# A loop over sequences written out on four engines of a transformer kernel

## The chip, the cores and the metric

The kernel runs on one core of one Trainium2 chip. The metric is the device time of one execution in microseconds (us); lower is better. Several executions are timed, and one more is profiled, which gives the trace that all rows below come from.

## The reference, cut to what matters

The whole program is two blocks on an input of 8 sequences of 256 tokens with 128 features: first a recurrent part (a spiking network that feeds a mixture of experts, then an LSTM), then a transformer of 6 layers over the LSTM's output. Only the transformer is touched here. Per layer it computes:

```python
for i in range(DEPTH):                                  # 6 layers
    x = attn_layer(shift_tokens(x), Wqkv[i], q_scale[i], k_scale[i], Wo[i]) + x
    x = ffn_layer(shift_tokens(x), ln_g[i], ln_b[i], W1[i], b1[i], W2[i], b2[i]) + x
...
# attn_layer: q, k, v of 16 heads of 64; q and k normalised to length one, scaled and rotated;
# attention in windows of 32 tokens that also see the window before; projection by Wo
# ffn_layer: layer norm, W1 to two halves a and gate, a * gelu(gate), W2
```

## The kernel before, in words

`transformer` (from L555) treats one layer of one sequence as one step `n`; there are NS = 6 layers x 8 sequences = 48 of them. Each step has four units `g` = 0 to 3, one for each group of four heads. Everything is fp32 and stays in SBUF; the residual stream of the eight sequences is one tile that appears in the rows as `hs`.

Each engine has its own list of work for a unit, `unit(n, g)`, written in the order in which that engine is to do it. The lists are software-pipelined: in unit (n, g) TensorE (PE) projects queries and keys of group g (L789, in two halves) and values (L804), transposes the normalised queries and keys of the group before (L826) and computes its scores (L877 adds the mask, L885 multiplies), transposes the probabilities of the group before that (L840), and multiplies probabilities by values (L863) and projects the output (L899) of the group three back. The feed-forward part of step n-2 or n-3 is put between: variance (L923) and down projection (L952) in g = 1, up projection (L915) in g = 2 and g = 3, mean (L944) in g = 3.

VectorE (DVE) does the rotation (`t_cosp` L1154, `t_sinp` L1155 and L1156, each for two halves), sums of squares (L1164, L1167, then `t_ss` L1169 over both), in g = 3 two copies of the next step's input to `t_xs` (L1131, L1132), the maxima and differences of the scores (`t_smax` L1190, `t_ssub` L1198), the inverse norms (L1180, L1182, `t_rn` L1184), the sums of the probabilities (`t_psm` L1204, `t_pinv` L1208) and the residuals (`hs` L1215, L1247). ScalarE (ACT) squares (`t_sq` L986, L990), copies results out of PSUM (`t_oT` L1038, `t_qT` L1012, `t_kT` L1017, `t_vn` L997, `t_pT` L1031, `t_fa`/`t_fg` L1050), and does the exponentials (`t_prob` L1024); at the end of unit g = 0 it computes the gelu, with a table load before and after it (L1085, L1086). GpSimd (POOL) adds the two rotation products (L1293), applies the inverse norms (`t_qkn` L1302), divides the probabilities (L1326), and multiplies in the feed-forward part (L1312, L1320).

The engines meet through semaphores that only count up. An instruction of step n waits for a count that depends on n, such as `4 * n + g`. `schedule(eng, unit)` (L672) runs the lists: steps 0 to 2 are written out in Python, steps 3 to 47 are a hardware loop (`eng.Fori(3, NS)`) whose body is one step of four units, and steps 48 to 50 are written out again and drain the pipeline. It is called once each for PE, ACT, DVE and POOL. In the written-out steps `n` is a Python number, and waits and addresses are constants of the instructions. In the loop `n` is a register: each engine computes the counts it waits for, and the addresses that depend on the sequence (`seq`, L687) or the layer (`lay` in `rotate`, `base` in `project`), with register instructions (ALU_OP and FUSED_REGOPS in the trace) ahead of the instruction that needs them, and ends the body with a compare and a branch at L678. Functions such as `has`, `live` and `loads` ask `whole(n)`, whether n is a Python number, and take the ends of the pipeline into account.

The sync engine (SP) does not use `schedule`. It has loops of its own for the copies that shift the values by a window (L732, L733) and for the loads of the next layer's weights.

Of the kernel before, what the change touches and what calls it, by code (L numbers as in the profile page):

```python
# [20 lines left out]
GROUPS, GH = 4, 4  # L21
QK = 2 * GH * HD
VC = GH * HD
GC = QK + VC
# [531 lines left out]
def transformer(nc, io, x, x1):  # L556
# [4 lines left out]
    with ctx:  # L561
# [6 lines left out]
        NS = LAYERS * B  # L568
# [83 lines left out]
        def whole(n):  # L652
            return isinstance(n, int)

        def live(n):

            return not whole(n) or 0 <= n < NS

        def has(n, g, back):

            return not whole(n) or 0 <= 4 * n + g - back < 4 * NS

        def loads(n, back):

            return (n - back) // B + 1 if whole(n) else (n + (B - back)) >> 3
# [6 lines left out]
        def schedule(eng, unit):  # L672


            for n in range(3):
                for g in range(GROUPS):
                    unit(n, g)
            with eng.Fori(3, NS) as n:  # L678
                for g in range(GROUPS):
                    unit(n, g)  # L680
            for n in range(NS, NS + 3):
                for g in range(GROUPS):
                    unit(n, g)

# [87 lines left out]
        def _(pe):  # L772
# [3 lines left out]
            def project(n, g):  # L776
                if g == 0:
                    pe.wait_ge(xs_ok, n + 1)
                    pe.wait_ge(in_w, 16 * loads(n, 0))
                base = g * GC if whole(n) else ((n >> 3) & 1) * (GROUPS * GC) + g * GC  # L780
                before = has(n, g, 1)
                for j in range(TILES):
                    if before and j == 0:
                        pe.wait_ge(sq_ok, (4 * n + g) * TILES)
                    if before and j == 1:
                        pe.wait_ge(rot_ok, (4 * n + g) * TILES)
                    if j == 1 and has(n, g, 3):
                        values_ready(n, g)
                    pe.matmul(p_qk[j][:], xs[:, j * 128:(j + 1) * 128], wqkv[:, bass.ds(base, QK)],  # L789
                              start=True, stop=True).then_inc(qk_mm, 1)  # L790

            def project_v(n, g):
                base = g * GC if whole(n) else ((n >> 3) & 1) * (GROUPS * GC) + g * GC
                before = has(n, g, 1)
                if before:
                    pe.wait_ge(v_ok, 4 * n + g)
                    if g == 3 and live(n - 2):
                        pe.wait_ge(up_ok, FCH * (n - 2) + 1)
                    if g == 0 and live(n - 3):
                        pe.wait_ge(up_ok, FCH * (n - 2))  # L800
                    if g == 2 and live(n - 3):
                        pe.wait_ge(ffn_ok, n - 2)
                for j in range(TILES):
                    last = pe.matmul(p_v[:, j * VC:(j + 1) * VC], xs[:, j * 128:(j + 1) * 128],  # L804
                                     wqkv[:, bass.ds(base + QK, VC)], start=True, stop=True)
                last.then_inc(v_mm, 1)
# [36 lines left out]
            def values_ready(n, g):  # L843
                u = 4 * n + g - 3
                pe.wait_ge(vp_ok[(g + 1) % GROUPS], 32 * n + 32 if g == 3 else 32 * n)
                if has(n, g, 4):
                    pe.wait_ge(oT_ok, u)
                pe.wait_ge(pT_ok, u + 1)
                pe.wait_ge(sub_ok, min(u + 2, 4 * NS) if whole(n) else u + 2)
# [105 lines left out]
            def unit(n, g):  # L955
                if has(n, g, 0):
                    project(n, g)
                if has(n, g, 3):
                    values(n, g)
                if has(n, g, 1):  # L960
                    turn(n, g)
                if has(n, g, 0):
                    project_v(n, g)
                if has(n, g, 1):
                    scores(n, g)
                if has(n, g, 2):
                    turn_probs(n, g)
                mean(n, g)
                if has(n, g, 3):
                    out_proj(n, g)  # L970
                feed_forward(n, g)
                down(n, g)

            schedule(pe, unit)

        @block.scalar
        def _(act):
# [110 lines left out]
            def unit(n, g):  # L1088
# [24 lines left out]
                variance(n, g)  # L1113

            schedule(act, unit)

        @block.vector
        def _(dve):
# [130 lines left out]
            def unit(n, g):  # L1249
# [24 lines left out]
                ffn_residual(n, g)  # L1274

            schedule(dve, unit)

            dve.wait_ge(ffn_ok, NS)
# [160 lines left out]
```

## Time and profile before

| what | us |
|---|---|
| median of 3 runs | 2465.15 (2464.92 to 2467.23) |
| the profiled execution, its own time | 2466.67 |
| its span, first to last instruction of the core | 2464.9 |
| first projection of the transformer (L789) | at 663.74 |
| steps 4 to 46, from one step to the next | 36.6 each |

The rows below are of four kinds. A row of the timeline begins with the start in us from the span's start and the duration; then come engine, line, operation, output<-input, shape, and how many instructions it merges; in brackets stands how long the engine had been idle before it and whose end released it ("issue": nothing that the profile shows). A row of the chain gives start, duration and the instruction to which that piece is put down, going backwards from the last one to what released it. A row of windows gives the busy time of each engine in a stretch. A row of a DMA queue gives packets, megabytes, and the time its packets took as a share of 16 engines over the stretch.

### The profile page before, as it was taken

The numbers are of one execution on the slowest core, as the hardware profiler recorded it, in microseconds if no ns is written. First come the engines' busy times: TensorE is split into PE (matmuls) and PEld (weight loads), VectorE is DVE, ScalarE is ACT, GpSimd is POOL, SyncE is SP. The second block draws the span as 40 slices with busy tenths as digits, with TensorE's granted clock in tenths as the row PEclk, the third lists the DMA queues.
The fourth block names the chain that finished last, engine by engine and source line by source line (L and its number), as shares of the span: only waits on it lengthen the run. The fifth ranks groups of instructions, "written<-read, shape, count | busy, mean of one in ns | idle before, by whom it ended". The sixth has DMA issues, their size and how long they took to land.

```text
span 2464.9 us, 101324 instructions
## 1 busy us (share of the span) xinstructions
PE 2179.1 (88%) x38761; PEld 1604.1 (65%) x38761; DVE 1949.2 (79%) x6272; ACT 1470.9 (60%) x3309; POOL 1279.2 (52%) x1346
## 2 busy tenths in 40 slices
PE   5888898887399999999999999999999999999995
PEld 3676677675266666666666666666666666666663
DVE  4666667665498888888888888888888888888883
ACT  1222223222167777777777777777777777777774
POOL 3000000000276676666666766666676667666662
PEclk9655555555599999999999999999999999999997
DMA  2000000000210001100011000110002100110000
GB/s 71 2 3 3 3 3 2 3 2 2 94 33 29 26 23 59 35 26 23 25 60 35 22 26 26 56 35 26 26 22 66 29 26 22 35 35 26 23 26 22
DMA packets 44966, 68.49 MB, mean 28 GB/s; under 512 B 14805, under 2 KB 22669, under 8 KB 43665
## 3 DMA queue, kind: packets, MB, share of 16 engines
q1 hardware_dynamic: 43648, 65.42, 8.7%
q8 instruction: 95, 1.56, 0.3%
q10 hardware_dynamic: 1168, 1.06, 0.1%
q14 instruction: 55, 0.44, 0.1%
HBM read 21.37 MB, written 1.05 MB: 9 GB/s over the span
## 4 chain that ended last, share of the span: by engine, by line
PE 24%; DVE 23%; issue 13%; ACT 10%; DVEq 2%; POOL 1%; ACTq 0%; SPq 0%; DMA 0%; POOLq 0%
PE p_b L899 3%; PE p_qk L789 3%; DVE t_cosp L1154 3%; PE p_so L885 3%; DVE t_sinp L1156 3%; DVE t_ss L1167 3%; PE p_v L952 3%; DVE t_smax L1190 3%; DVE t_psm L1204 3%; ACT L1086 2%; PE p_t L840 2%; PE p_so L863 2%; PE p_v L915 2%; PE p_v L804 2%; DVE t_sinp L1155 2%
## 5 line engine op out<-in xcount | busy, mean ns | idle before, releaser
L1302 POOL TENSOR_TENSOR t_qkn<-t_cosp,t_rn 128x512 f32<-128x512 f32 x384 | 392.2, 1042 | 419.5 <-DVE t_rn L1184 419.5
L1293 POOL TENSOR_TENSOR t_cosp<-t_cosp,t_sinp 128x512 f32<-128x512 f32 x384 | 493.2, 1287 | 138.1 <-DVE t_sinp L1156 138.1
L789 PE MATMUL p_qk<-t_wqkv,t_xs 128*128 (+1 forms) x768 | 384.1, 604 | 34.2 <-DMA t_wqkv<-in_wqkv 17.4
L538 POOL TENSOR_TENSOR hs<-h,halves 128x8 f32 (+1 forms) x256 | 53.5, 209 | 552.0 <-DVE h L434 552.0
L1154 DVE TENSOR_TENSOR t_cosp<-p_qk,t_tab 128x512 f32<-128x512 f32 x384 | 263.2, 685 | 81.7 <-ACT t_sq L986 58.1
L288 PEld LDWEIGHTS p_gates<-hp,whp 128*128 128x128 bf16 x6144 | 197.5, 105 | 160.7 <-DVE hp L432 121.0
L288 PE MATMUL p_gates<-hp,whp 128*128 128x8 bf16 x6144 | 211.4, 169 | 93.8 <-DVE hp L432 81.8
L863 PEld LDWEIGHTS p_so<-t_pT,t_vp 64*64 64x64 f32 x6144 | 162.8, 134 | 144.4 <-issue 144.4
L789 PEld LDWEIGHTS p_qk<-t_wqkv,t_xs 128*128 128x128 f32 x768 | 138.3, 190 | 167.1 <-issue 153.9
L331 ACT ACTIVATE th<-p_gates 128x32 f32<-128x32 f32 x256 | 50.6, 198 | 297.9 <-PE p_gates L288 297.9
L1326 POOL TENSOR_TENSOR t_prob<-t_prob,t_pinv 128x512 f32<-128x512 f32 x192 | 208.6, 1087 | 5.4 <-DVE t_pinv L1208 5.4
L899 PE MATMUL p_b<-t_oT,t_wo 128*128 128x256 f32 x768 | 198.1, 380 | 2.1 <-issue 2.1
L804 PE MATMUL p_v<-t_wqkv,t_xs 128*128 (+1 forms) x768 | 199.3, 382 | 0.0
L863 PE MATMUL p_so<-t_pT,t_vp 64*64 64x32 f32 x6144 | 195.5, 222 | 0.0
L863 PE MATMUL p_so<-t_pT,t_vn 64*64 64x32 f32 x6144 | 191.5, 219 | 0.0
L986 ACT ACTIVATE t_sq<-p_qk 128x512 f32<-128x512 f32 x192 | 114.7, 597 | 108.7 <-PE p_qk L789 102.0
L1204 DVE TENSOR_REDUCE t_psm<-t_prob 128x8 f32<-128x512 f32 x192 | 131.4, 684 | 58.5 <-ACT t_prob L1024 58.5
L1024 ACT ACTIVATE t_prob<-t_ssub 128x512 f32<-128x512 f32 x192 | 121.2, 631 | 90.7 <-DVE t_ssub L1198 90.7
L885 PE MATMUL p_so<-t_kT,t_qT 64*32 64x64 f32 x12288 | 165.2, 225 | 0.0
L863 PEld LDWEIGHTS p_so<-t_pT,t_vn 64*64 64x64 f32 x6144 | 163.9, 135 | 0.0
L885 PEld LDWEIGHTS p_so<-t_kT,t_qT 64*32 64x32 f32 x12288 | 134.1, 105 | 40.6 <-issue 40.6
L1038 ACT ACTIVATE t_oT<-p_so 128x512 f32<-128x512 f32 x192 | 114.9, 599 | 76.2 <-PE p_so L863 76.2
(176 smaller groups left out, 5302.2 us busy)
## 6 DMA issues: line engine op xcount, KB each, us to landing
t_vp<-t_vn SPq DMA_DIRECT2D x192, 192.0 KB, 2.4
t_wqkv<-in_wqkv SPq DMA_DIRECT2D x6, 1536.0 KB, 7.2
t_vp<-t_vn SPq DMA_DIRECT2D x192, 32.0 KB, 2.0
t_wo<-in_wo SPq DMA_DIRECT2D x6, 512.0 KB, 3.7
t_w<-in_w SPq DMA_DIRECT2D x6, 342.0 KB, 3.0
w<-in_e_w SPq DMA_DIRECT2D x2, 1024.0 KB
t_w<-in_w SPq DMA_DIRECT2D x6, 171.0 KB
xT<-in_xT SPq DMA_DIRECT2D x4, 256.0 KB, 5.9
```

What stands on the lines that cost most here:

```text
L288: last = pe.matmul(p_gates[j // SG][:, col:col + B], whp[:, w, g * 128:(g + 1) * 128], hp[:, k, :], start=False, stop=(k == 2), skip_group ...
L789: pe.matmul(p_qk[j][:], xs[:, j * 128:(j + 1) * 128], wqkv[:, bass.ds(base, QK)], start=True, stop=True).then_inc(qk_mm, 1)
L804: last = pe.matmul(p_v[:, j * VC:(j + 1) * VC], xs[:, j * 128:(j + 1) * 128], wqkv[:, bass.ds(base + QK, VC)], start=True, stop=True)
L863: last = pe.matmul(p_o[64 * par:64 * par + 64, r, at:at + WIN], v[rows, s, j, h * HD:(h + 1) * HD], pT[rows, (g + 1) % 2, 2 * par + hp, (2 ...
L885: last = pe.matmul(p_s[q * WIN:(q + 1) * WIN, par, col:col + 2 * WIN], qT[rows, hp, t:t + WIN], kT[rows, hp, t:t + 2 * WIN], start=False, ...
L899: last = pe.matmul(p_b[:, 0:T], wo[:, (2 * (g - 3) + hp) % 8, :], oT[:, hp, :], start=(hp == 0), stop=(hp == 1))
L1024: act.activation(prob[:, (g + 1) % 2], ssub[:].rearrange("p a q c -> p (a q) c"), ACT.Exp).then_inc(exp_ok, 1)
L1154: dve.tensor_tensor(c, q, table(0, 0, HD), ALU.mult)
L1204: dve.tensor_reduce(psm[:], prob[:, (g + 1) % 2], AX.X, ALU.add).then_inc(inv_ch, 1)
L1293: pool.tensor_tensor(cosp[:, j, :], cosp[:, j, :], sinp[:, j, :], ALU.add).then_inc(add_ok, 1)
L1302: pool.tensor_tensor(qkn[:, j, :].rearrange("p (h d) -> p h d", d=HD), cosp[:, j, :].rearrange("p (h d) -> p h d", d=HD), rn[:, j, :].unsq ...
L1326: pool.tensor_tensor(p, p, pinv[:].unsqueeze(2).broadcast_to([128, 2 * GH, 2 * WIN]), ALU.mult).then_inc(prob_ok, 1)
```

## The change

The function that runs the lists no longer makes a hardware loop: all 51 steps are written out for each of the four engines, so that `n` is a Python number everywhere. The two `base` lines take the weight slot from n instead of assuming slot 0 for a Python number (for the first three steps, which are all of layer 0, that gives the same address). SP's program is as before.

```diff
         def schedule(eng, unit):
-            for n in range(3):
-                for g in range(GROUPS):
-                    unit(n, g)
-            with eng.Fori(3, NS) as n:
-                for g in range(GROUPS):
-                    unit(n, g)
-            for n in range(NS, NS + 3):
+            for n in range(NS + 3):
                 for g in range(GROUPS):
                     unit(n, g)
...
             def project(n, g):
...
-                base = g * GC if whole(n) else ((n >> 3) & 1) * (GROUPS * GC) + g * GC
+                base = ((n >> 3) & 1) * (GROUPS * GC) + g * GC
...
             def project_v(n, g):
-                base = g * GC if whole(n) else ((n >> 3) & 1) * (GROUPS * GC) + g * GC
+                base = ((n >> 3) & 1) * (GROUPS * GC) + g * GC
```

## Rows read from the trace of the kernel before

**Rows 1.** Windows, step n = 20: PE, PEld, DVE, ACT, POOL busy; clock, DMA.
```profile
1383.42:1420.04 36.62, 34.23 (x640) 24.60 (x639) 32.13 (x78) 27.09 (x55) 24.90 (x22) 1.00 0.08 25
```
**Rows 2.** Timeline of PE in step n = 20, units g = 0 and g = 1.
```profile
1383.42 1.88 PE L789 MATMUL p_qk<-t_wqkv,t_xs 128*128 x4
...
1394.67 0.63 PE L826 MATMUL p_a<-t_ident,t_qkn 128*128 128x128 f32 x4 [0.46 <-POOL t_qkn L1302]
...
1398.20 0.38 PE L877 MATMUL p_so<-t_mask,t_identb 128*128 128x256 bf16 x2 [1.60 <-ACT t_kT L1017]
...
1400.66 0.59 PE L923 MATMUL p_a<-t_xq,t_ones 128*128 128x256 f32 x2
```
**Rows 3.** Chain of waits from 1398.2 to 1435.2, one step of the loop.
```profile
1409.76 0.88 PE p_v L915 x4
...
1410.74 0.07 ACT t_fa L1050
...
1412.62 0.70 DVE t_psm L1204
...
1428.57 0.05 ACT t_prob L1024
...
1434.83 0.38 PE p_so L877 x2
```
**Rows 4.** Timeline of DVE in the loop, from g = 2 to g = 3.
```profile
1417.64 0.17 DVE L1169 TENSOR_SCALAR t_ss<-t_ss 128x16 f32<-128x16 f32 x1
1418.00 0.28 DVE L1131 COPY t_xs<-hs 64x256 f32 x1 [0.19 <-issue]
```
**Rows 5.** Timeline of DVE in the written-out step n = 2.
```profile
753.98 0.69 DVE L1204 TENSOR_REDUCE t_psm<-t_prob 128x8 f32<-128x512 f32 x1 [0.44 <-ACT t_prob L1024]
...
759.00 0.17 DVE L1169 TENSOR_SCALAR t_ss<-t_ss 128x16 f32<-128x16 f32 x1
759.09 0.28 DVE L1131 COPY t_xs<-hs 64x256 f32<-64x256 f32 x1
```
**Rows 6.** Timeline of DVE across the loop's jump, n = 19 to n = 20.
```profile
1383.75 0.18 DVE L1184 SCALAR_TENSOR_TENSOR t_rn<-t_nt,t_ers 128x16 f32<-128x16 f32 x1
...
1385.96 0.69 DVE L1154 TENSOR_TENSOR t_cosp<-p_qk,t_tab 128x512 f32<-128x512 f32 x1 [0.37 <-issue]
...
1391.22 0.69 DVE L1198 TENSOR_TENSOR t_ssub<-p_so,t_smax 128x512 f32<-128x512 f32 x1
```
**Rows 7.** Timeline of DVE from n = 1 to n = 2, both written out.
```profile
727.80 0.17 DVE L1184 SCALAR_TENSOR_TENSOR t_rn<-t_nt,t_ers 128x16 f32<-128x16 f32 x1
...
729.41 0.69 DVE L1154 TENSOR_TENSOR t_cosp<-p_qk,t_tab 128x512 f32<-128x512 f32 x1
...
734.79 0.69 DVE L1198 TENSOR_TENSOR t_ssub<-p_so,t_smax 128x512 f32<-128x512 f32 x1
```
**Rows 8.** Timeline of POOL at the same place in the loop.
```profile
1387.39 1.28 POOL L1293 TENSOR_TENSOR t_cosp<-t_cosp,t_sinp 128x512 f32<-128x512 f32 x1 [0.35 <-DVE t_sinp L1156]
```
**Rows 9.** Timeline of POOL at that place between written-out steps.
```profile
731.06 1.27 POOL L1293 TENSOR_TENSOR t_cosp<-t_cosp,t_sinp 128x512 f32<-128x512 f32 x1
```
**Rows 10.** Timeline of PE in step n = 3, the loop's first.
```profile
775.52 0.38 PE L877 MATMUL p_so<-t_mask,t_identb 128*128 128x256 bf16 x2 [1.60 <-ACT t_kT L1017]
```
**Rows 11.** Timeline of DVE in the loop, unit g = 1.
```profile
1396.74 0.69 DVE L1154 TENSOR_TENSOR t_cosp<-p_qk,t_tab 128x512 f32<-128x512 f32 x1 [1.29 <-ACT t_sq L986]
```
**Rows 12.** DMA queues, instruction packets, 834 to 2409, in the loop.
```profile
q14 instruction: 2, 0.02, 0.0%
```
**Rows 13.** DMA queues, instruction packets, 694 to 762, written-out steps.
```profile
q8 instruction: 11, 0.18, 1.1%
```
**Rows 14.** DMA queues, instruction packets, 0 to 650, the recurrent part.
```profile
q8 instruction: 74, 1.21, 0.8%
```
**Rows 15.** Timeline of PE in the written-out step n = 2.
```profile
732.09 0.38 PE L877 MATMUL p_so<-t_mask,t_identb 128*128 128x256 bf16 x2
...
734.55 0.59 PE L789 MATMUL p_qk<-t_wqkv,t_xs 128*128 128x512 f32 x1
```

## Prediction

> **What bounds the kernel now.** I read the profile in four views, from coarse to fine. First the busy times of one step in the loop: a step takes 36.62 us and PE is busy for 34.23 of them, DVE for 32.13 [rows 1]. So PE is nearly full, and everything that can be won in a step without giving PE less work is its idle time, 36.62 - 34.23 = 2.39 us. The reader should take from this that the loop has a hard floor not far below.
>
> Second, the timeline of PE, to see where those 2.39 us lie. They are all in unit g = 1, and the largest piece is 1.60 us in front of L877, where PE waits for ACT's copy of the keys; 0.46 us stand before L826, which waits for POOL [rows 2]. The other units run without a gap.
>
> Third, the chain of waits from one L877 of unit g = 1 to the next, 36.63 us later [rows 3]. It tells why ACT is late. PE runs from L877 without a pause to the up projection in g = 2, which ends at 1410.64. Then ACT takes over (`t_fa` at 1410.74, later the exponentials), at 1412.62 DVE (`t_psm`), and DVE keeps the chain for 16 us, through unit g = 3, the loop's jump and unit g = 0, until its `t_ssub` lets ACT compute the exponentials at 1428.57. ACT then does the gelu with its two table loads, and only after that the copy of the keys for which PE waits at 1434.83. The step is thus a closed circle of PE, ACT, DVE, ACT, PE. What is taken out of the DVE part of it comes out of every step; what is taken out of PE's or POOL's register work elsewhere does not.
>
> Fourth, the timeline of DVE inside that part, in the loop and in the written-out steps, where the same units already run with constants. This is the view that prices the change.
>
> **The change part by part.** It removes from PE, ACT, DVE and POOL all register instructions that compute counts and addresses, and the compare and branch. It adds no operation and moves none; SP's list and its DMAs stay. What it adds is code: the loop's body was in the engines' instruction memory, and straight code has to be brought in.
>
> *The copies to `t_xs` in g = 3.* In the loop the first copy starts at 1418.00, 0.36 us after `t_ss`, 0.19 of it idle and released by nothing but the engine's own issue [rows 4]: the address of the next sequence is computed there, and nothing hides it, because `t_ss` has just emptied the queue by waiting for the sum before it. In the written-out step the same distance is 759.09 - 759.00 = 0.09 us [rows 5]. Gain 0.36 - 0.09 = 0.27 us, on the circle.
>
> *The jump.* In the loop `t_cosp` of the next step starts 1385.96 - 1383.75 = 2.21 us after `t_rn`, with 0.37 us of idle issue ahead of it [rows 6]; between written-out steps it is 729.41 - 727.80 = 1.61 [rows 7], 0.60 less. Not all of that counts, since POOL becomes the next thing to be late: its first L1293 waits 0.35 us for DVE in the loop [rows 8] and not at all between written-out steps [rows 9], so POOL can move by 0.35 and no further. What counts is the distance from `t_rn` to `t_ssub`, which has both in it: 1391.22 - 1383.75 = 7.47 us [rows 6] against 734.79 - 727.80 = 6.99 [rows 7]. Gain 0.48 us. The same operations run in both, POOL's L1312 included.
>
> *The rest of the circle.* Between the end of the up projection and `t_fa` 0.10 us pass [rows 3], partly behind register instructions of ACT. The written-out steps don't show this handover clean, so I bound it: the gain is at least 0 and at most the 0.10. I take 0.05. The gelu and table loads have constants already, and PE's register work runs while its matmuls are queued: after the up projection there is no idle PE to be had.
>
> *Register work outside the circle* (DVE in g = 1 and g = 2, all of POOL and PE) I cost at nothing. DVE's cover there is its own waiting for ACT: 1.29 us before L1154 in g = 1 [rows 11]. Were that cover gone, DVE's own time would be the bound, but at 32.13 us busy it is further away than PE.
>
> *A check on the sum.* The passage from step 2 to step 3 is half the change: the `t_xs` copies have constants and there is no jump yet, while the loop's first unit has its register work. From `t_psm` at 753.98 [rows 5] to L877 at 775.52 [rows 10] it is 21.54 us; in the loop 1434.83 - 1412.62 = 22.21 [rows 3]. That is 0.67 less, against 0.27 + 0.35 = 0.62 from the rows for copies and POOL. PE's L877 still waited its 1.60 us [rows 10]: nothing else had become the bound.
>
> *Code fetch.* From 834 to 2409 there are 2 instruction packets [rows 12]: the loop runs out of memory that is already filled. Between 694 and 762 there are 11 of 16 KB on q8 [rows 13], one per 6.2 us. I cost this at nothing: in that very stretch PE goes from L877 to the piece after L899 in 734.55 - 732.09 = 2.46 us [rows 15], in the loop in 1400.66 - 1398.20 = 2.46 [rows 2]. If a packet were waited for, 74 packets had 0.8% of 16 engines over 650 us [rows 14], so one takes about 0.008 x 16 x 650 / 74 = 1.1 us.
>
> *A rule that would make more of it.* The Trainium skill, page "Runtime: NRT & Kernel Launch", section "Instruction fetch mechanics", says that a taken branch to a page outside a window of two pages forces a fetch before execution goes on. If that held here, each jump would also cost a packet of 1.1 us, and the time would come out at about 2430 - 44 x 1.1 = 2382 us; the two packets in 43 steps speak against it, and the trace thus disagrees.
>
> **The sum.** The circle is closed 44 times from a loop step to a loop step (3 to 4 up to 46 to 47). 0.27 + 0.48 + 0.05 = 0.80 us; 44 x 0.80 = 35 us. From the profiled execution's 2466.67 us that leaves 2431.5; the median of the runs shown is 1.5 lower, so I say **2430 us**, 1.4% faster. Per step that is 35.8 us. The parts' bounds: 0.67 x 44 = 29 us, so 2436, at the low end; 0.85 x 44 = 37, so 2428, at the high end. With a little for changed overlap of DVE and POOL the likeliest case has 2424 to 2438.
>
> **The rivals.**
>
> *Slower: code fetch becomes a wait.* PE's stretch on the circle, 12.4 us from L877 to the end of the up projection, takes in 2 packets. If each is waited for in full, a step gains 0.80 and loses 2.2: 2430 + 44 x 2.2 = 2527 us. It decides from 0.40 us per packet on. For it: the 48 steps now stream all the time, beside weight loads that the short stretch did not have. Against it: rows 15, and the recurrent part, which streams one packet in 9 us [rows 14]. Chance 0.09.
>
> *Nothing happens.* The register work is off the path, because DVE waits 1.29 us for ACT in g = 1 [rows 11] and PE, the fullest engine, hides its own. Time 2465. Against it: ACT is late there because of DVE's `t_ssub` in g = 0, and the passage from 2 to 3 did get shorter. Chance 0.06.
>
> *Less than forecast.* The circle opens, and another one holds after half the gain, for instance POOL's or DVE's with a different overlap: 2438 to 2460, say 2448. For it: `t_ss` and POOL's L1293 already meet in g = 0, where POOL sets the pace. Chance 0.13.
>
> *More than forecast.* All idle PE goes, 44 x 2.39 = 105 us, 2360; or the jump costs what the rule above says, 2382. Against both: PE still waited 1.60 us in the passage from 2 to 3. Chance 0.05.
>
> **How the numbers follow.** The forecast has the remaining 0.67, and its time is the one given. To leave out no more than 2 in 10 I take half of the lesser gain in and reach a little past the likeliest case below: 2412 to 2449 us. Faster is the forecast and the rivals with a larger or a smaller gain, 0.67 + 0.05 + 0.13 = 0.85; same 0.06, slower 0.09. A difference under 0.2%, 5 us, can't be told from none in this kernel.
>
> **What would show it.** In the trace of after: step length 35.8 us; `t_xs` 0.09 us behind `t_ss`; from `t_rn` to `t_ssub` over the end of a step 6.99 us; no idle POOL before the first L1293 in g = 0; PE's wait at L877 still there, near 1.6 us, with the smaller waits of g = 1 shrunk; no ALU_OP, FUSED_REGOPS or branch but SP's; an instruction packet on q8 every 6 to 7 us to the end. It would be wrong if PE showed idle time of the kind "issue" between matmuls in g = 1 or g = 2, if DVE had gaps that wander from step to step (fetch), or if the step settled at another length with L877 no longer waiting.

## The result, and the profile after

The changed kernel takes 2427.91 us in the median of 4 runs (2422.91 to 2431.74); the kernel before, run beside it, takes 2465.48 (2464.92 to 2467.23). The ratio is 0.9845, with an interval of 0.9826 to 0.9865. The forecast was 2430 us, within 2412 to 2449.

The profiled execution of after took 2426.49 us, its span is 2424.7. All lines of the file are six lower than before: the projection L789 is now L783, the mask L877 is L871, `t_cosp` L1154 is L1148, and so on.

First one step by windows; the columns are those of [rows 1].

```profile
1436.87:1472.70 35.83, 33.89 (x640) 24.68 (x638) 31.60 (x77) 27.00 (x56) 24.82 (x22) 1.00 0.10 29
```

The step has shrunk from 36.62 to 35.83 us, 0.79 us, at the same granted clock of 1.00; the forecast was 35.8.

Next the timeline of DVE in step n = 20, from the end of step 19 into unit g = 0, and further on in g = 3.

```profile
1365.24 0.17 DVE L1178 SCALAR_TENSOR_TENSOR t_rn<-t_nt,t_ers 128x16 f32<-128x16 f32 x1
...
1366.85 0.68 DVE L1148 TENSOR_TENSOR t_cosp<-p_qk,t_tab 128x512 f32<-128x512 f32 x1
...
1370.37 0.69 DVE L1161 TENSOR_REDUCE t_ss<-t_sq 128x8 f32<-128x512 f32 x1 [0.33 <-ACT t_sq L984]
1371.10 0.52 DVE L1163 TENSOR_SCALAR t_ss<-t_ss 128x16 f32<-128x16 f32 x1
1371.53 0.68 DVE L1184 TENSOR_REDUCE t_smax<-p_so 128x8 f32<-128x512 f32 x1
1372.24 0.69 DVE L1192 TENSOR_TENSOR t_ssub<-p_so,t_smax 128x512 f32<-128x512 f32 x1
...
1398.63 0.18 DVE L1163 TENSOR_SCALAR t_ss<-t_ss 128x16 f32<-128x16 f32 x1
1398.72 0.28 DVE L1125 COPY t_xs<-hs 64x256 f32<-64x256 f32 x1
...
1400.06 0.69 DVE L1192 TENSOR_TENSOR t_ssub<-p_so,t_smax 128x512 f32<-128x512 f32 x1
```

From `t_rn` to `t_ssub` it is now 1372.24 - 1365.24 = 7.00 us (7.47 in [rows 6]), and `t_xs` starts 0.09 us behind `t_ss` (0.36 in [rows 4]). The idle "issue" is gone in both places. A wait is new: `t_ss` L1161 of g = 0 waits 0.33 us for ACT's second square. It did not decide, because behind it the small `t_ss` L1163 takes 0.52 us instead of 0.18 (in the loop it took 0.70 at this place, from 1389.80). What it waits for is seen in POOL's timeline at the same place:

```profile
1368.49 1.28 POOL L1287 TENSOR_TENSOR t_cosp<-t_cosp,t_sinp 128x512 f32<-128x512 f32 x1
1369.73 0.62 POOL L1306 TENSOR_TENSOR t_xq<-t_xc 128x256 f32<-128x256 f32 x1
1370.30 1.28 POOL L1287 TENSOR_TENSOR t_cosp<-t_cosp,t_sinp 128x512 f32<-128x512 f32 x1
```

POOL runs through, without the 0.35 us of [rows 8], and its last addition ends at 1371.58, within 0.04 us of the end of `t_ss`. So it looks as if POOL's order sets when DVE goes on here; e5 below tests it. The chain of waits follows semaphores, and none stands between POOL and `t_ss`, so in the chain of after this hold shows only as "issue":

```profile
1371.10 0.10 DVE t_ss L1163
1371.19 0.34 issue
```

PE's waits from 834 to 2370 (us in total, times, longest):

```profile
PE p_so L871 <- ACT t_kT L1011: 68.7, 43, 1.6
PE p_a L820 <- POOL t_qkn L1296: 14.3, 42, 0.5
PE p_so L879 <- issue: 0.8, 1, 0.8
```

The wait in front of the scores is still 68.7 / 43 = 1.60 us per step [rows 2]; that for POOL fell from 0.46 to 0.34. The third row is a single event, in step 8. It stands in PE's timeline there:

```profile
966.58 0.74 PE L879 MATMUL p_so<-t_kT,t_qT 64*32 64x64 f32 x51
968.16 0.34 PE L879 MATMUL p_so<-t_kT,t_qT 64*32 64x64 f32 x13 [0.84 <-issue]
968.43 0.65 PE L834 MATMUL p_t<-t_ident,t_prob 128*128 128x128 f32 x4
```

In the midst of the score matmuls PE stands still for 0.84 us. The code does stream now: these are the instruction packets from 834 to 2409, where before there were two [rows 12].

```profile
q8 instruction: 223, 3.65, 1.0%
q14 instruction: 74, 0.61, 0.1%
```

223 packets on q8 in 1575 us are one in 7.1 us. The step 8 took 36.88 us, step 9 behind it 35.50: the loss is 1.05 us, of which 0.33 comes back at once. Step 11 is 0.31 us longer than the others; e10 comes back to both.

One part of the difference has nothing to do with the change. In the profiled pair the span fell by 2464.9 - 2424.7 = 40.2 us, but 663.74 - 657.37 = 6.4 of them lie ahead of the first projection of the transformer, in the recurrent part, whose program is the same. From the first projection to the end it is 1801.2 us before and 1767.3 after, 33.9 less. Over all kernels below that first projection stands between 657.2 and 663.7 us, without relation to what was changed behind it. That scatter, 6.5 us, comes near the 9 us between the runs of after. The experiments are therefore read by their step length and by the time from the first projection to the end ("transformer").

### The profile page after: what moved, and what is told of

It reads as the page before. It is cut to its first block, busy times and chain, and to the rows that moved or that the text cites. A ratio compares the mean times of both kernels' runs of the same rounds, so it can differ in the third digit from the quotient of the medians.

```text
span 2424.7 us, 96232 instructions
## 1 busy us (share of the span) xinstructions
PE 2157.7 (89%) x38761; PEld 1600.6 (66%) x38761; DVE 1925.1 (79%) x6270; ACT 1466.7 (60%) x3309; POOL 1275.7 (53%) x1346
## 3 DMA queue, kind: packets, MB, share of 16 engines
HBM read 21.37 MB, written 1.05 MB: 9 GB/s over the span
## 4 chain that ended last, share of the span: by engine, by line
PE 47%; ACT 11%; DVE 7%; issue 6%; POOL 1%; SPq 0%; DMA 0%; POOLq 0%; DVEq 0%; ACTq 0%
PE p_qk L783 10%; PE p_so L857 6%; PE p_b L893 5%; PE p_so L879 4%; PE p_a L820 3%; PE p_t L834 3%; PE p_v L909 3%; PE p_v L798 3%; PE p_v L946 3%; ACT L1080 2%; ACT t_kT L1011 2%; PE p_so L871 2%; ACT t_qT L1006 2%; PE p_b L820 2%; DVE t_ssub L1192 2%
## 5 line engine op out<-in xcount | busy, mean ns | idle before, releaser
L783 PE MATMUL p_qk<-t_wqkv,t_xs 128*128 128x512 f32 x768 | 373.7, 601 | 21.3 <-DMA t_wqkv<-in_wqkv 17.6
L1148 DVE TENSOR_TENSOR t_cosp<-p_qk,t_tab 128x512 f32<-128x512 f32 x384 | 262.8, 684 | 78.9 <-ACT t_sq L980 71.3
L783 PEld LDWEIGHTS p_qk<-t_wqkv,t_xs 128*128 128x128 f32 x768 | 142.2, 191 | 139.7 <-issue 123.5
L798 PE MATMUL p_v<-t_wqkv,t_xs 128*128 128x256 f32 x768 | 198.4, 381 | 0.0
L879 PE MATMUL p_so<-t_kT,t_qT 64*32 64x64 f32 x12288 | 165.4, 224 | 0.8 <-issue 0.8
L879 PEld LDWEIGHTS p_so<-t_kT,t_qT 64*32 64x32 f32 x12288 | 134.1, 105 | 41.4 <-issue 41.4
```

Source lines behind the costliest of these rows:

```text
L879: last = pe.matmul(p_s[q * WIN:(q + 1) * WIN, par, col:col + 2 * WIN], qT[rows, hp, t:t + WIN], kT[rows, hp, t:t + 2 * WIN], start=False, ...
L1148: dve.tensor_tensor(c, q, table(0, 0, HD), ALU.mult)
```

## The experiments

The step is the median distance between first projections of PE, steps 4 to 45. Each ratio is against runs of the kernel before on the same chip (medians 2464.6 to 2465.7).

| kernel | step | first projection at | transformer | median of runs | ratio |
|---|---|---|---|---|---|
| before | 36.62 | 663.74 | 1801.2 | 2465.48 | |
| after | 35.83 | 657.37 | 1767.3 | 2427.91 | 0.9845 [0.9826, 0.9865] |
| e1_dve_out | 35.86 | 662.13 | 1768.9 | 2432.56 | 0.9859 [0.9843, 0.9875] |
| e2_dve_loop | 36.58 | 659.61 | 1800.4 | 2462.45 | 0.9990 [0.9980, 0.9999] |
| e3_pe_loop | 35.83 | 661.22 | 1768.2 | 2429.12 | 0.9847 [0.9831, 0.9864] |
| e11_dve_pair | 36.54 and 38.85 | 659.07 | 1858.3 | 2521.42 | 1.0230 [1.0213, 1.0247] |
| e6_shift_late | 36.22 | 658.93 | 1783.3 | 2445.72 | 0.9923 [0.9907, 0.9940] |
| e13_out_shift_late | 35.71 | 657.88 | 1762.8 | 2424.96 | 0.9841 [0.9824, 0.9857] |
| e7_extra_g3 | 36.50 | 660.73 | 1799.7 | 2461.37 | 0.9981 [0.9972, 0.9991] |
| e8_extra_g1 | 35.83 | 663.08 | 1771.1 | 2433.17 | 0.9862 [0.9846, 0.9879] |
| e5_xq_last | 35.65 | 659.91 | 1758.1 | 2421.14 | 0.9820 [0.9804, 0.9837] |
| e9_pe_loop_xq_last | 35.66 | 659.54 | 1756.6 | 2420.35 | 0.9817 [0.9800, 0.9833] |
| e12_best | 35.66 | 663.33 | 1757.9 | 2420.69 | 0.9812 [0.9796, 0.9829] |
| e10_small_load | 35.83 | 657.23 | 1767.0 | 2426.02 (one run) | |

The theory under test is the circle of the prediction: PE, ACT, DVE from `t_psm` in g = 2 to `t_ssub` in the next g = 0, ACT, PE; only register work and the jump inside DVE's stretch cost time. The main rival is that the register work of every engine counts.

### Which engine's loop: e1, e2, e3

`schedule` gets a flag, so that each engine may keep the hardware loop or have it written out.

```diff
-        def schedule(eng, unit):
+        def schedule(eng, unit, loop):
...
-            schedule(dve, unit)
+            schedule(dve, unit, False)    # e1: False for DVE alone; e2: True for DVE alone; e3: True for PE alone
```

> Only DVE is written out; PE, ACT and POOL keep the loop over steps 3 to 47. Theory of the circle: the gain sits in DVE's stretch from t_psm in g = 2 to t_ssub in the next g = 0, so nearly all of it comes from DVE alone: step 35.85 to 35.9 us, time 2429 to 2434. Rival, that every engine's register work counts alike: about half the gain, step 36.2, time 2447. Rival, that the gain came from PE or POOL: step 36.6, time 2465.

> The opposite half: PE, ACT and POOL are written out, DVE keeps the loop. Theory of the circle: step 36.55 to 36.62 us, time 2460 to 2466, nothing or next to nothing. Rival, that every engine's register work counts alike: step 36.2, time 2447. If PE's long straight code alone cost something, it would be above 2466.

> PE keeps the loop; ACT, DVE and POOL are written out. Theory: PE's register work hides behind its queued matmuls, so the step stays 35.83 us; PE's instruction packets (q8) stop between steps 4 and 46, and with them the long score matmul of step 8, so about 1 us less than the changed kernel: 2424 to 2429. Rival, that PE's written-out addresses carry part of the gain: step 36.0 or more, 2435 or more.

Writing out DVE alone gives 36.62 - 35.86 = 0.76 of the 0.79 us. Writing out the three others and leaving DVE gives 36.62 - 36.58 = 0.04. The rival's 36.2 is not met by either. In e2, DVE's waits from 840 to 2340 still have the rows of the loop:

```profile
DVE t_cosp L1155 <- issue: 14.8, 40, 0.4
DVE t_xs L1132 <- issue: 7.7, 41, 0.2
```

These are 0.37 and 0.19 us per step, the two gaps of [rows 4, 6]. In e3 PE's loop costs nothing (35.83), the queue q8 carries no instruction packet from 834 to 2300, and step 8 takes 35.83 us. The 1 us less that was expected from step 8 does not show in the whole: the transformer takes 1768.2 us against 1767.3, with step 0 longer by 0.85 (33.19 against 32.34).

### The jump or the register work: e11

The prediction's term of 0.48 us was called "the jump". This kernel has half the jumps and all the register work of DVE's loop.

```diff
+                for n in range(4):
+                    for g in range(GROUPS):
+                        unit(n, g)
+                with eng.Fori(4, NS, 2) as n:     # DVE alone
+                    for g in range(GROUPS):
+                        unit(n, g)
+                    for g in range(GROUPS):
+                        unit(n + 1, g)
```

> PE, ACT and POOL written out; DVE loops over steps 4 to 47 with two steps in the body, so half of its jumps are gone and all of its register work stays. With one step in the body the step was 36.58 us, written out 35.83. If the term of 0.48 us is the compare and the branch, a step that ends without a jump takes 36.1 us and one with it 36.6, the mean 36.34, the time 2450. Rival, that it is the register work ahead of the next step's instructions: all steps 36.58, 2462.

Neither number came: the kernel is 2.3% slower than before. The steps tell why. Their lengths alternate, 36.54 us for a step that is entered without a jump, and 38.85 for one with it; on five of the 21 jumps, in every eighth step, it is near 40.9. DVE's timeline, first into a step with a jump, then into one without it:

```profile
866.18 0.17 DVE L1187 SCALAR_TENSOR_TENSOR t_rn<-t_nt,t_ers 128x16 f32<-128x16 f32 x1
...
870.66 0.69 DVE L1157 TENSOR_TENSOR t_cosp<-p_qk,t_tab 128x512 f32<-128x512 f32 x1 [2.79 <-issue]
...
905.03 0.17 DVE L1187 SCALAR_TENSOR_TENSOR t_rn<-t_nt,t_ers 128x16 f32<-128x16 f32 x1
...
907.20 0.69 DVE L1157 TENSOR_TENSOR t_cosp<-p_qk,t_tab 128x512 f32<-128x512 f32 x1 [0.32 <-issue]
```

Without a jump the distance from `t_rn` to `t_cosp` is 2.17 us, nearly the 2.21 of the loop [rows 6] and far from the 1.61 of written-out code [rows 7]. Taken alone, this would say that the 0.48 us are register work ahead of the next step's first instructions, and that the compare and branch add no more than 0.04. But the two-step body has a pause of its own in just this place. The rows below are instructions that DVE's sequencer carries out there: line, operation, count, duration in ns (least/median/most), first and last start (to 0.1 us). First the kernel before at its jump, then e11 where it has none:

```profile
L678 DVEq COMPARE_BRANCH  x1: 56/56/56, 1385.3 to 1385.3; - x1
L678 DVEq FUSED_REGOPS  x1: 74/74/74, 1385.6 to 1385.6; - x1
L1143 DVEq ALU_OP  x1: 40/40/40, 1385.7 to 1385.7; - x1
L1154 DVEq FUSED_REGOPS  x1: 115/115/115, 1385.8 to 1385.8; - x1
```

```profile
L1146 DVEq ALU_OP  x1: 45/45/45, 906.6 to 906.6; - x1
L1157 DVEq FUSED_REGOPS  x2: 57/80/104, 907.0 to 907.6; - x2
```

At the jump the sequencer pauses for 0.2 to 0.3 us behind the branch, and hardly between the two register instructions L1143 and L1154. Without the jump it pauses for about 0.4 us between the same two (L1146 and L1157 there), and the profile shows nothing that it waits for. So e11 took out one pause and got another of about the same length in its place: it does not separate the jump from the register work. Without its pause `t_cosp` would stand about 2.17 - 0.4 = 1.8 us behind `t_rn` (an estimate from these rows), so most of the 2.21 - 1.61 = 0.60 us may be the jump's after all. The split of the 0.48 us stays open.

With a jump in the two-step body DVE stands idle for 2.79 us. The instruction packets from 834 to 2300 are

```profile
q14 instruction: 131, 1.07, 0.2%
```

where e2, with one step in DVE's body, has 37 in the same window: 94 more, some 4.9 for each of the 19 jumps in it. Code is brought in again at every jump of the two-step body; for the one-step body it was not (2 packets in 43 steps, [rows 12]). The sum fits: 16 jumps of 2.3 us (38.85 - 36.54) and 5 of 4.3 are 58.3 us; the transformer takes 1858.3 - 1800.4 = 57.9 us more than in e2.

The Trainium skill, page "Runtime: NRT & Kernel Launch", section "Instruction fetch mechanics", says that a taken branch out of the window in memory stalls for a fetch. The two-step body agrees with it (2.3 us per jump, 4.9 packets); the one-step body stays clear of it, so its two packets did not speak against the rule, as the prediction has it.

### The copies to t_xs: e6, e13

```diff
-                shift(n, g)
                 if has(n, g, 1):
                     maxima(n, g)
+                shift(n, g)
```

e6 is this edit in the kernel before, with its loop; e13 is the same edit in the changed kernel.

> The kernel before, loop and all, with one call moved: DVE's copies to t_xs in g = 3 stand behind the maxima instead of ahead of them, so that their address is computed while t_smax runs (0.68 us) and not behind a wait that has just emptied the engine. If the term for the copies is right, the step loses 0.27 us without any writing out: 36.35 us, 44 x 0.27 = 12 us, 2453. Rival, that this register work was hidden already or that the later t_xs makes PE wait for its first projection: 36.6 us or more, 2465 or more.

> The changed kernel with only the copies to t_xs moved behind the maxima. In the loop this move gave 0.40 us per step where 0.27 was forecast; from t_ss to t_ssub it left 1.30 us, against 1.43 in the changed kernel, since the copies now run while t_ssub waits for the maxima. If that is the reason: 0.13 us less per step, 35.70, time 2422. Rival, that nothing is left to win there: 35.83, 2428.

One moved line in the loop gives 0.40 us per step, half of what the whole writing out gives. The forecast was 0.27. DVE's timeline of e6 shows the rest; the line ahead of it is `t_ssub` of the kernel before, 1419.35 - 1417.64 = 1.71 us behind its `t_ss` [rows 4]:

```profile
1419.35 0.69 DVE L1198 TENSOR_TENSOR t_ssub<-p_so,t_smax 128x512 f32<-128x512 f32 x1
```

```profile
1406.41 0.17 DVE L1169 TENSOR_SCALAR t_ss<-t_ss 128x16 f32<-128x16 f32 x1
1406.49 0.68 DVE L1190 TENSOR_REDUCE t_smax<-p_so 128x8 f32<-128x512 f32 x1
1407.09 0.28 DVE L1131 COPY t_xs<-hs 64x256 f32 x1
1407.38 0.29 DVE L1132 COPY t_xs<-hs 64x255 f32 x1
1407.71 0.69 DVE L1198 TENSOR_TENSOR t_ssub<-p_so,t_smax 128x512 f32<-128x512 f32 x1
```

The address is computed while `t_smax` runs, and the copies then stand where `t_ssub` would have waited for `t_smax`. From `t_ss` to `t_ssub` it is 1.30 us, 0.41 less than in before, and 0.13 less than the 1.43 in after (1400.06 - 1398.63). The 0.40 is thus 0.27 of register work and 0.13 of a wait that the copies fill, and e13, where only the second part is left to win, gives 35.83 - 35.71 = 0.12.

### Two more instructions, on and off the circle: e7, e8

```diff
+            def extra(n, g, at):
+                if g == at and live(n):
+                    for i in range(2):
+                        dve.tensor_tensor(spare[i][:], maskf[:], maskf[:], ALU.mult)
...
+                extra(n, g, 3)        # e7, ahead of shift; e8: extra(n, g, 1) ahead of the second rotate
```

> The changed kernel with two more DVE multiplications of 128x256 (about 0.33 us each, into tiles that nobody reads) in g = 3 ahead of the copies to t_xs, so on the circle. Theory: all 0.66 us show up, step 36.5 us, 44 x 0.66 = 29 us, 2457. Rival, that DVE has slack there: step 35.83, 2428.

> The same two multiplications in g = 1, ahead of the second t_cosp, where DVE waits 1.59 us for ACT's squares. Theory: off the circle, step 35.83 us, 2428 (2423 to 2432). Rival, that any instruction of DVE costs its time wherever it stands: step 36.5, 2457.

In g = 3 they cost 36.50 - 35.83 = 0.67 us per step, as forecast; the time, 2461, is 4 us above the forecast, and 3.4 of them lie ahead of the first projection. In g = 1 they cost nothing per step, although they took far more time than meant. DVE's timeline has them first in e7 and then in e8:

```profile
1415.42 0.76 DVE L1247 TENSOR_TENSOR t_spare<-t_maskf 128x256 f32<-128x256 f32 x2
```

```profile
1385.85 2.16 DVE L1247 TENSOR_TENSOR t_spare<-t_maskf 128x256 f32<-128x256 f32 x2
1387.93 0.68 DVE L1149 TENSOR_TENSOR t_cosp<-p_qk,t_tab 128x512 f32<-128x512 f32 x1
```

In e8 they filled the whole wait of 1.59 us for ACT and delayed `t_cosp` by 0.4 more, and the step stayed at 35.83. The time, 2433, lies just outside the forecast 2423 to 2432. The time from the first projection is 3.8 us above after because steps 1 and 2, at the start, are 1.85 us longer each; the first steps are not held by the same circle.

### What holds now: e5, e9, e12

POOL's `t_xq` (L1306 in after) goes behind its division, out of the way of the second addition. e9 adds PE's loop, e12 PE's loop and the late copies.

```diff
                 hidden(n, g)
-                feed_forward(n, g)
                 if has(n, g, 0):
                     rotated(n, g, 1)
...
                 if has(n, g, 1):
                     divide(n, g)
+                feed_forward(n, g)
```

> The changed kernel with POOL's multiplication of the feed-forward part (t_xq, ahead of the second rotation sum in POOL's unit g = 0) moved to the end of POOL's unit. In the changed kernel DVE's t_ss of g = 0 takes 0.9 us where it takes 0.17 elsewhere, and ends with POOL's running sum: if POOL is what sets the pace there, the circle loses another 0.35 us: step about 35.48, time 2410 to 2416. Rival, that DVE's own order sets t_ssub and POOL only runs beside it: step 35.83, time 2423 to 2432. If t_xq is late for PE's variance matmul instead, the step is longer than 35.83.

> PE keeps the loop, ACT, DVE and POOL are written out, and POOL's t_xq goes to the end of its unit. If the two act apart, the step is 35.65 us as with t_xq moved alone, and the long score matmul of step 8 is gone as with PE looping alone: the transformer takes 1757 us from its first projection to the end, against 1758.1 with t_xq moved alone; in all 2420 (2416 to 2423). Rival, that PE's register work now stands on what is left of the circle: step 35.7 or more, 2423 or more.

> PE loops, ACT, DVE and POOL are written out, t_xq stands at the end of POOL's unit, and the copies to t_xs stand behind the maxima. With t_xq moved the step was 35.65 us and the circle no longer went through DVE's g = 3 alone. If DVE's stretch in g = 3 is still part of it: step 35.5, time 2414. Rival, that another circle, through PE's units g = 2 to g = 0 and ACT's squares, holds the step: 35.65 and 2419 to 2421.

(The 0.9 us in the first of these texts is wrong for the steady steps: `t_ss` of g = 0 takes 0.52 us there, and 0.92 in step 2 only.) DVE's timeline of e5, unit g = 0 of step 20:

```profile
1369.04 0.69 DVE L1161 TENSOR_REDUCE t_ss<-t_sq 128x8 f32<-128x512 f32 x1 [0.33 <-ACT t_sq L984]
1369.76 0.17 DVE L1163 TENSOR_SCALAR t_ss<-t_ss 128x16 f32<-128x16 f32 x1
...
1370.56 0.69 DVE L1192 TENSOR_TENSOR t_ssub<-p_so,t_smax 128x512 f32<-128x512 f32 x1
```

`t_ss` is back at 0.17 us, and from L1161 to `t_ssub` it is 1.52 us instead of 1.87. So POOL did set the pace there, and 0.35 us were taken out of the circle, as expected. But the step fell by 0.18 only: PE's unit g = 1 is 0.34 shorter (10.66 against 11.00), and unit g = 3 is 0.15 longer (8.84 against 8.69). The move also has a price: behind the moved `t_xq` POOL's second addition of g = 1 comes later, and `t_ss` of g = 1, which ends with it, takes 1.01 us, 0.44 in after. In the chain of waits of e5, one step on from L871, PE runs from L871 in g = 1 to L820 of the next g = 0 with no wait but 0.09 us, and only then ACT and DVE (`t_ss` L1161, waiting for ACT) take over. This is another circle: DVE's g = 3 is not on it. The chain of after has the same order, but there it hides POOL's hold on `t_ss`, and through POOL's `t_qkn`, which waits for `t_rn`, DVE's g = 3. What tells the two apart is `t_ss` (0.52 and 0.17 us) and e12: it shortens DVE's g = 3 by the 0.13 us of e13, and stays at 35.66, no gain. What makes PE's unit g = 3 longer was not taken apart further. e9 and e12 have no step more than 0.3 us above the others, as forecast for e9, but the 1.5 us that e9 wins (1758.1 to 1756.6) are less than the runs can tell. By their medians all three are faster than the changed kernel by some 7 us (2421.14, 2420.35 and 2420.69 against 2427.91), with 1756.6 to 1758.1 us for the transformer against 1767.3, and they are the best seen.

### The late packet: e10

```diff
-  sp.dma_start(wqkv[:, slot:slot + W], io["wqkv"][:, (l + 1) * W:(l + 2) * W]).then_inc(in_w, 16)
+  sp.dma_start(wqkv[:, slot:slot + 16], io["wqkv"][:, (l + 1) * W:(l + 1) * W + 16]).then_inc(in_w, 16)
```

> The changed kernel with SP's loads of the projection weights of layers 2 to 5 (1.5 MB each) cut to 16 columns, so those layers work with other weights than they should. It asks what made the score matmul of step 8 wait. If the instruction packet of PE came late because it met the weight load: no step more than 0.3 us above 35.83, and the transformer takes 1766 us from its first projection instead of 1767.3. Rival, that the packet is late for another reason, such as the place in the code: step 8 still takes about 36.9 us.

Step 8 takes 35.84 us, and PE's L879 there 0.86 us without a gap. Of the DMA queues from 956.5 to 965.6, ahead of that place, after has the first of these rows only, and e10 the second and third:

```profile
q1 hardware_dynamic: 407, 2.02, 61.4%
```

```profile
q1 hardware_dynamic: 448, 0.76, 27.7%
q8 instruction: 1, 0.02, 0.9%
```

In after no instruction packet comes in for over 9 us while 1.5 MB of weights do. So the load made the packet late. The other kernels agree: after, e2, e5, e7, e8, e11 and e13, with PE written out and the full load, each have one wait of 0.84 to 1.20 us of "issue" in the score matmuls of step 8 (e2 another of 1.13 in step 16, beside the next load). e1, e3, e9 and e12, where PE loops, have none, and neither has e10. The distance between packets alone does not do it: in after more than ten others over 9 us passed without a wait. Steps 8 and 9 together are 0.7 us shorter in e10; the transformer as a whole gained only 0.3 us, less than the 1.3 expected, with step 0 longer by 0.3.

Step 11 with 36.16 us (36.14 in after) is unmoved by the load. The cause seems to lie with DVE, which in step 10 of after, unit g = 3, has its only "issue" wait of the steps from 4 to 46:

```profile
1035.77 0.20 DVE L1202 RECIPROCAL t_pinv<-t_psm 128x8 f32<-128x8 f32 x1
1036.15 0.42 DVE L1209 TENSOR_TENSOR hs<-hs,p_b 128x256 f32<-128x256 f32 x1 [0.18 <-issue]
```

`hs` starts 0.38 us behind `t_pinv`, 0.12 in the next step. e10 and e13 have the same wait and the same long step 11. An instruction packet on q14 starts 0.7 us behind the start of `hs`, so this may be the entry of DVE into its next piece of code; that is not shown.

## Why the prediction was right, step by step

**The circle.** Right. e1, e2, e7 and e8 place the gain in DVE's stretch: 0.76 of 0.79 us from DVE alone, 0.67 lost by 0.66 us of work put there, nothing lost per step by more work in g = 1. Once the loop is gone, the circle runs from DVE's `t_rn` through POOL to `t_ss` (e5).

**The copies, 0.27 us.** Right in size (0.36 to 0.09 us behind `t_ss`) and confirmed by e6 and e13 as 0.40 - 0.13: this part is register work, won with the loop kept.

**The jump, 0.48 us.** Right in size (7.00 against a forecast 6.99 us from `t_rn` to `t_ssub`); the name is not shown. I had compared a loop with straight code, which differ in the jump and in the register work, and named the whole by the more visible one. e11 was to separate the two and does not, since its step without a jump (36.54 against 36.58) has a pause of its own. The forecast did not suffer, since the change removes both. The rows show where the 0.48 us lie: POOL's first addition starts 3.64 us behind `t_rn` in the loop [rows 6, 8] and 1368.49 - 1365.24 = 3.25 now, 0.39 less, and from `t_smax` to `t_ssub` it is 1391.22 - 1390.42 = 0.80 us in the loop and 0.71 now, 0.09 less.

```profile
1390.42 0.68 DVE L1190 TENSOR_REDUCE t_smax<-p_so 128x8 f32<-128x512 f32 x1
```

**POOL next to be late.** Right: POOL's idle 0.35 us is gone, and e5 shows that POOL held DVE's `t_ss` by 0.35 us. That is also why the saving counted as 0.48 and not as the 0.60 seen at `t_cosp`.

**The handover, 0.05.** Not shown. All of PE, ACT and POOL together give 0.03 to 0.04 us (e1 against after, e2 against before).

**Register work elsewhere at nothing.** Right for PE and POOL (e2, e3). For DVE in g = 1 and g = 2 no run tests it alone; the 0.76 us of e1 leave 0.01 beside 0.27 and 0.48.

**Code fetch at nothing.** Right but for two events: from step 4 to step 46 PE waited for code once, 0.84 us, because the packet met a weight load (e10), and step 11 lost 0.31 us, perhaps to DVE's code. The rival needed 0.40 us on each of 2 packets in every step. What the prediction did not see is that fetch costs more in a loop than in straight code when the loop's body no longer stays in memory (e11).

**The sum.** 44 x 0.79 = 34.8 us, less 0.7 for steps 8 and 9 and 0.3 for step 11, is 33.8, and the transformer took 33.9 less, where 35 were forecast. The medians differ by 37.6; the 3.7 us that are left are put down to the recurrent part, whose scatter over the traces is 6.5 us. That the median came within 2 us of the forecast is thus in part luck; that the step came within 0.03 us is not.

## What to carry to other kernels

The work of a loop cost time here only on the engine, and in the stretch, that closes the step; find that stretch first, since writing out one engine of four gave 0.76 of 0.79 us. Inside it, register work that stands behind a wait can be hidden behind a long instruction: moving one call gave half of the gain with the loop kept. Once the loop is written out, the next limit is close by (POOL's order gave 0.18 of 0.35 us before another circle held), so read the new waits before going on. Unrolling by a little can be worse than not at all: the two-step body had its code brought in again at each jump, for 2.3 us, while straight code streamed nearly unseen. And look into the trace before a step without a jump is taken for one without the jump's cost: e11 had a new pause in the same place.

## What the runs showed of the hardware that was not expected

*A DVE instruction waits for a POOL instruction without a semaphore between them.* `t_ss` L1163 takes 0.17 to 0.18 us alone and 0.52 us beside POOL's addition, and ends with it. The two multiplications of e8 took 2.16 us beside POOL, 0.76 in e7. POOL's instructions next to them grew too:

```profile
1386.28 1.45 POOL L1294 TENSOR_TENSOR t_cosp<-t_cosp,t_sinp 128x512 f32<-128x512 f32 x1
1387.69 2.00 POOL L1321 TENSOR_TENSOR t_fh<-t_fa,t_fg 114x768 f32<-114x768 f32 x1
```

by 0.19 us each, from 1.26 and 1.81 in after. It looks as if the two engines took turns, a whole instruction at a time; DVE's instructions that read PSUM (`t_cosp`, 0.68 us) show nothing of it.

The Trainium skill, page "SBUF — State Buffer", section "SBUF: two separate sides", says that DVE and GpSimd share a pair of ports under an exclusive lock that is held for a whole instruction; DVE takes it for instructions in a two-port mode or with two inputs in SBUF. These rows agree with it: the two multiplications of e8 have both inputs in SBUF.

*A packet of instructions can be late behind a load.* With 1.5 MB coming in, none came on q8 for over 9 us where one in 7.1 us is the mean, and PE stood for 0.84 us; with the load cut to 16 columns it did not (e10).

*A longer loop body can be slower than both a shorter one and none.* With one step in the body of DVE's loop a step took 36.58 us, with two 36.54 and 38.85 in turn, and written out 35.83.
